# Node rows' products of the gates in three fp32r passes instead of fp32

**Trace summary.** One profiled execution on the slowest core, in us unless ns is written; L12 is line 12 of the kernel. 1 busy time (PEld: TensorE's weight loads), 2 busy tenths in 40 slices (PEclk: granted clock), 3 DMA queues, 4 the chain that ended last, 5 costly groups with the idle time before them and its releaser, 6 DMA issues.

```text
span 1116.5 us, 17521 instructions
## 1 busy us (share of the span) xinstructions
PE 1065.0 (95%) x7382; PEld 881.4 (79%) x7382; DVE 762.4 (68%) x1084; ACT 573.1 (51%) x604; POOL 182.5 (16%) x100
## 2 busy tenths in 40 slices
PE   6999999999999999999999989899999999999987
PEld 5889986545799964547689689758999999999974
DVE  8794755888643168885354665656888888888852
ACT  0433226888433168883243544325666666666630
POOL 3525602555100025551000000000000000000000
PEclk9999999999999999999999999999999999999999
DMA  8142285121044382220244004408777777777720
GB/s 288 13 163 92 86 273 165 58 60 55 4 170 167 123 244 59 58 58 1 85 166 171 32 1 170 166 1 296 255 254 254 243 256 244 255 243 255 245 86 29
DMA packets 82290, 163.18 MB, mean 146 GB/s; under 512 B 4044, under 2 KB 60136, under 8 KB 81918
## 3 DMA queue, kind: packets, MB, share of 16 engines
q1 hardware_dynamic: 80736, 151.86, 40.8%
q0 software_dynamic: 1472, 10.15, 3.4%
HBM read 158.35 MB, written 0.80 MB: 143 GB/s over the span
## 4 chain that ended last, share of the span: by engine, by line
PE 78%; DVE 13%; issue 4%; ACT 2%; DMA 1%; POOL 1%; SPq 0%; DVEq 0%; POOLq 0%; ACTq 0%
PE PS L1044 19%; PE PS L734 7%; PE PS L896 7%; PE PS L750 5%; PE PS L656 4%; PE PS L1027 4%; PE PS L475 4%; PE PS L1058 4%; PE PS L632 3%; PE PS L545 3%; PE PS L488 3%; PE PS L557 3%; PE PS L790 2%; PE PS L961 2%; DVE PRD L1630 1%
## 5 line engine op out<-in xcount | busy, mean ns | idle before, releaser
L1864 DVE TENSOR_TENSOR Wlo<-W,Whi 128x2304 fp32r<-128x2304 f32 x68 | 173.7, 2555 | 43.5 <-ACT Whi L1383 43.5
L1383 ACT CAST Whi<-W 128x2304 fp32r<-128x2304 f32 x68 | 144.5, 2127 | 0.0
L1044 PE MATMUL PS<-Whi,Mhi 128*128 128x384 f32 x408 | 137.9, 338 | 0.0
L1044 PE MATMUL PS<-Wlo,Mhi 128*128 128x384 f32 x408 | 136.5, 334 | 0.0
L1044 PE MATMUL PS<-Whi,Mlo 128*128 128x384 f32 x408 | 136.4, 334 | 0.0
L447 POOL TENSOR_TENSOR PRDP<-arena 128x1024 f32<-128x1024 f32 x48 | 114.6, 2387 | 113.1 <-PE PS L750 84.2
L734 PE MATMUL PS<-QH,SEL 128*128 128x512 f32 x384 | 115.8, 422 | 5.1 <-ACT xT L1223 1.4
L1244 ACT ACTIVATE arena<-PS 128x1024 f32<-128x1024 f32 x96 | 98.5, 1026 | 23.4 <-PE PS L734 23.4
L734 PEld LDWEIGHTS PS<-QH,SEL 128*128 128x128 f32 x384 | 64.8, 188 | 55.0 <-DVE PRD L1630 21.2
L1244 ACT ACTIVATE PS<-PS 128x1024 f32<-128x1024 f32 x96 | 98.0, 1021 | 2.6 <-PE PS L734 2.6
L1044 PEld LDWEIGHTS PS<-Whi,Mlo 128*128 128x128 f32 x408 | 76.7, 188 | 0.0
(11 more groups left out here) (288 smaller groups left out, 2367.5 us busy)
## 6 DMA issues: line engine op xcount, KB each, us to landing
W<-in_L_rel SPq DMA_DIRECT2D x68, 1152.0 KB, 5.6
W<-in_W_rel SPq DMA_DIRECT2D x6, 2304.0 KB, 8.7
W<-in_W SPq DMA_DIRECT2D x6, 2304.0 KB, 8.4
arena<-in_qU SPq DMA_DIRECT2D x96, 128.0 KB, 2.6
W<-in_WqT SPq DMA_DIRECT2D x4, 2304.0 KB, 9.7
W<-in_W_root SPq DMA_DIRECT2D x2, 2304.0 KB, 13.8
W<-in_WgT SPq DMA_DIRECT2D x2, 2304.0 KB, 9.1
QH<-QH POOLq DMA_DIRECT2D x2, 1536.0 KB, 9.9
```

Of the source, the lines that this page charges most:

```text
L1044: mm = pe.matmul(PS[:, 4 + s % 2, 0:HALF], MS[a][mb][:, k, j * P:(j + 1) * P], WS[b][w % 3][:, k, :], start=n == 0, stop=n == 17)
L1383: nc.scalar.copy(WS[0][w % 3][:], W[(FIRST34 + r) % 2][:, :, q * HALF:(q + 1) * HALF]).then_inc(w_hi, 1)
L1864: V.tensor_tensor(WS[1][w % 3][:], W[(FIRST34 + r) % 2][:, :, q * HALF:(q + 1) * HALF], WS[0][w % 3][:].bitcast(F32), ALU.subtract).then_i ...
```

**Timings so far.**

| | before |
|---|---|
| time, median of 3 (us) | 1119.62 |
| all three (us) | 1119.64, 1119.62, 1117.02 |
| profiled execution, time (us) | 1118.25 |
| its span (us) | 1116.5 |
| granted TensorE clock, share of full speed | 0.995 |
| busy PE / DVE / ACT / POOL (us) | 1065.0 / 762.4 / 573.1 / 182.5 |
| chain that ended last: PE / DVE / issue / ACT / DMA / POOL | 78% / 13% / 4% / 2% / 1% / 1% |

**Reference program.**

```python
def _gate(h, q, Wg, bg, Wq, bq):
    h3 = h.reshape(B, N, F)                                   # B = 8, N = 32, F = 768
    hg = jnp.einsum('bnf,gf->bng', h3, Wg[:, :F])             # node rows with Wg: changed
    qg = jnp.einsum('blf,gf->blg', q, Wg[:, F:]) + bg
    attn = jax.nn.sigmoid(hg[:, :, None, :] + qg[:, None, :, :])
    qi = jnp.einsum('bnlf,blf->bnf', attn, q)
    alpha = jax.nn.sigmoid(jnp.einsum('bnf,gf->bng', h3, Wq[:, :F])   # node rows with Wq: changed
                           + jnp.einsum('bnf,gf->bng', qi, Wq[:, F:]) + bq)
    hn = alpha * jnp.tanh(qi) + (1.0 - alpha) * h3
    return hn.reshape(B * N, F)

h = relu(_rgcn(x, W_rel1, W_root1, b1, src, dst, edge_type))   # one root and three relation products
h = _gate(h, query_embs, Wg, bg, Wq, bq)                       # gate of layer g = 0
h = relu(_rgcn(h, W_rel2, W_root2, b2, src, dst, edge_type))
h = _gate(h, query_embs, Wg, bg, Wq, bq)                       # gate of layer g = 1
```

**Change tried.** The four products of the node rows (Wg and Wq's first half, in both gates) are done in three fp32r passes. ScalarE copies hT to the high part TS[0] after all relus, VectorE subtracts to get the low part TS[1], and the weights are split by thirds by ScalarE (into WH) and GpSimd (in place, into WR), as thirds 12 to 23 of the series that the first layer began. The first third of each gate is split ahead of the relus (in the second gate the first two). Reloads of the buffers now wait for the counter of used thirds. WH shares its memory with biasN, so the five bias loads move behind both gates' loops in GpSimd's order, and VectorE's wait for them moves to their first use. Some semaphores are merged with others.

```diff
+def weights_of(w):
+
+    return 1 + w // 3 if w < 18 else 6 + w // 3
...
@@ SyncE
-                elif m in (3, 4, 5, 6):
-                    sp.wait_ge(wr_used, 3 * (m - 2))
+                elif m in (3, 4, 5, 6, 7, 8, 14, 15):
+                    sp.wait_ge(wr_used, 3 * (m - 2 if m < 9 else m - 7))
                     sp.sem_inc(w_used, 1)
...
@@ GpSimd
             for w in range(9, 12):
                 third_lo_first(w)
-            pool.wait_ge(wr_used, 3 * (R3 + 1))
-            for i, n in enumerate(("b_gcn", "L1_b", "L2_b1", "L2_b2", "b_rgcn")):
-                pool.dma_start(biasN[:, i, :], A[n].partition_broadcast(P)).then_inc(small_in, 16)
-
             for g in range(2):
+                for w in range(6 * g + 12, 6 * g + 18):
+                    third_lo_first(w)
                 pool.wait_ge(hg_ready, GATE_B * (g + 1))
                 pool.dma_start(QH[1][64:P], QH[0][64:P]).then_inc(hg_copied, 16)
...
+            pool.wait_ge(wr_used, 24)
+            for i, n in enumerate(("b_gcn", "L1_b", "L2_b1", "L2_b2", "b_rgcn")):
+                pool.dma_start(biasN[:, i, :], A[n].partition_broadcast(P)).then_inc(small_in, 16)
...
@@ TensorE
-                natural3(hT, W[(m0 + 4) % 2], bank=3, first=True, last=True,
-                         ready=lambda j: pe.wait_ge(relu_done, 3 * g + j + 1)).then_inc(w_used, 1)
+
+                def node_part():
+
+                    for q in range(3):
+                        w = 12 + 6 * g + q
+                        pe.wait_ge(wr_ready, w + 1)
+                        Wg = (WH[(w + 1) % 3][:].rearrange("p k c n -> p k (c n)"),
+                              WR[(m0 + 4) % 2][:, :, q * THIRD:(q + 1) * THIRD])
+                        for ks in ((0, 1), (2, 3), (4, 5)) if q == 0 else (range(KC),):
+                            for t in range(NT):
+                                at = 3 * t + q
+                                for k in ks:
+                                    if q == t == 0 and k % 2 == 0:
+                                        pe.wait_ge(hs_ready, 6 * g + k // 2 + 1)
+                                    for a, b in ((0, 0), (1, 0), (0, 1)):
+                                        mm = pe.matmul(PS[:, 3 + at // 2, (at % 2) * THIRD:(at % 2 + 1) * THIRD],
+                                                       TS[a][:, k, t * P:(t + 1) * P], Wg[b][:, k, :],
+                                                       start=k == 0 and a == b == 0 and at in (0, 3, 4),
+                                                       stop=k == KC - 1 and b == 1 and q == 2, skip_group_check=True)
+                        mm.then_inc(wr_used, 1)
+
+                node_part()
...
-                weights(m0 + 5)
-                turned_product(0, hT, W[(m0 + 5) % 2], between=first_sums, bank_sem=hq_done).then_inc(w_used, 1)
+                for q in range(3):
+                    w = 15 + 6 * g + q
+                    pe.wait_ge(wr_ready, w + 1)
+                    Wq1 = (WH[(w + 1) % 3], third_turned(WR[(m0 + 5) % 2], q))
+                    for c in range(2):
+                        first_sums(2 * q + c - 1)
+                        for k in range(KC):
+                            for a, b in ((0, 0), (1, 0), (0, 1)):
+                                mm = pe.matmul(PS[:, q, c * NODES:(c + 1) * NODES], Wq1[b][:, k, c, :], TS[a][:, k, :],
+                                               start=k == 0 and a == b == 0 and c == 0, stop=k == KC - 1 and b == 1 and c == 1,
+                                               skip_group_check=True)
+                    mm.then_inc(wr_used, 1)
...
@@ ScalarE
                         if p < R3:
                             third_hi_turned(3 * p + 4)
+                    third_hi_first(18)
+                    third_hi_first(19)
...
+                def node_high(j):
+
+                    nc.scalar.copy(TS[0][:, 2 * j:2 * j + 2, :], hT[:, 2 * j:2 * j + 2, :]).then_inc(hs_hi, 1)
+
                 if g == 0:
+                    third_hi_first(12)
                     act.wait_ge(relu_bias_in, 48)
                     act.wait_ge(rows_looked, EC // 2)
...
                     ins.then_inc(relu_done, 1)
-                act.wait_ge(w_used, 7 * g + 6)
+                for j in range(3):
+                    act.wait_ge(relu_done, 3 * g + j + 1)
+                    node_high(j)
+                if g == 0:
+                    third_hi_first(13)
+                third_hi_first(6 * g + 14)
+                for w in range(6 * g + 15, 6 * g + 18):
+                    third_hi_first(w)
+                act.wait_ge(wr_used, 6 * g + 15)
                 for b in range(GATE_B):
                     nc.scalar.copy(node_rows(0, b), tiles3(3)[32 * b:32 * b + 32]).then_inc(hg_hi, 1)
...
@@ VectorE
             dve.wait_ge(slot_found, EC)
+            for j in range(3):
+                ks = slice(2 * j, 2 * j + 2)
+                dve.wait_ge(hs_hi, j + 1)
+                V.tensor_tensor(TS[1][:, ks, :], hT[:, ks, :], TS[0][:, ks, :].bitcast(F32), ALU.subtract).then_inc(hs_ready, 1)
...
             for g in range(2):
+                if g == 1:
+                    node_low(6)
                 for b in range(GATE_B):
```

More of the change, by code:

```diff
@@ L87 @@
 EHALF = EC // 2
+ROWS2_SET = 4
 def build(nc, A):
@@ L246, in build @@
         pool_step, consts = sem("pool_step"), sem("consts")
-        rows2_set, bg_hi, bg_ready, half_read = sem("rows2_set"), sem("bg_hi"), sem("bg_ready"), sem("half_read")
+        bg_hi, bg_ready, half_read = sem("bg_hi"), sem("bg_ready"), sem("half_read")
         dve_step = sem("dve_step")
@@ L265, in build @@
         wr_hi, wr_ready, wr_used = sem("wr_hi"), sem("wr_ready"), sem("wr_used")
-        hq_done, hq_copied, aq_done = sem("hq_done"), sem("hq_copied"), sem("aq_done")
+        hq_copied, aq_done = sem("hq_copied"), sem("aq_done")
         h_turned, hN_ready = sem("h_turned"), sem("hN_ready")
@@ L269, in build @@
         gcn_scaled, gcn_sum = sem("gcn_scaled"), sem("gcn_sum")
-        cn_turned, cn_copied, cn_ready = sem("cn_turned"), sem("cn_copied"), sem("cn_ready")
+        cn_turned, cn_copied = sem("cn_turned"), sem("cn_copied")
         rows_done, xT_dve, hT_act, hT_dve, evicted = (sem(n) for n in ("rows_done", "xT_dve", "hT_act", "hT_dve", "evicted"))
@@ L384, in _ @@
             then(nc.gpsimd.memset(ROWS2F[0:1, :], 1.0))
-            nc.gpsimd.memset(ROWS2F[32:33, :], 1.0).then_inc(rows2_set, 1)
-            pool.wait_ge(rows2_set, 1)
+            then(nc.gpsimd.memset(ROWS2F[32:33, :], 1.0))
+            rows2_set = steps[0]
+            assert rows2_set == ROWS2_SET
             then(nc.gpsimd.iota(relid[:], pattern=[[1, R34]], base=0, channel_multiplier=0,
@@ L411, in third_lo_first @@
             def third_lo_first(w):
-                part = third_turned(WR[(1 + w // 3) % 2], w % 3)
+                part = third_turned(WR[weights_of(w) % 2], w % 3)
                 pool.wait_ge(wr_hi, w + 1)
-                nc.gpsimd.tensor_tensor(part, third_turned(W[(1 + w // 3) % 2], w % 3), WH[(w + 1) % 3][:].bitcast(F32),
+                nc.gpsimd.tensor_tensor(part, third_turned(W[weights_of(w) % 2], w % 3), WH[(w + 1) % 3][:].bitcast(F32),
                                         ALU.subtract).then_inc(wr_ready, 1)
@@ L651, in split_product @@
                                     if p == 0:
-                                        pe.wait_ge(hs_ready, k // 2 + 1)
+                                        pe.wait_ge(hs_ready, 3 + k // 2 + 1)
                                     else:
@@ L711, in _ @@
                 pe.wait_ge(dinv_sd, 1)
-                if g:
-                    pe.wait_ge(w_used, m0 + 4)
-                weights(m0 + 4)
                 if g == 0:
                     pe.wait_ge(slot_found, EC)
-                natural3(hT, W[(m0 + 4) % 2], bank=3, first=True, last=True,
-                         ready=lambda j: pe.wait_ge(relu_done, 3 * g + j + 1)).then_inc(w_used, 1)
+                def node_part():
[17 more added lines that the diff above has]
+                node_part()
                 if g == 0:
@@ L1147, in third_hi_first @@
             def third_hi_first(w):
-                m = 1 + w // 3
+                m = weights_of(w)
                 if w % 3 == 0:
@@ L1154, in third_hi_first @@
                 nc.scalar.copy(WH[(w + 1) % 3][:], third_turned(W[m % 2], w % 3)).then_inc(wr_hi, 1)
-            act.wait_ge(rows2_set, 1)
+            act.wait_ge(pool_step, ROWS2_SET)
             nc.scalar.copy(ROWS2[:], ROWS2F[:]).then_inc(bg_hi, 1)
@@ L1225, in _ @@
                 for j in range(2):
-                    act.wait_ge(hq_done, 2 * g + j + 1)
+                    act.wait_ge(wr_used, 6 * g + 16 + j)
                     hq_copy(j)
@@ L1229, in _ @@
                     if c == 2:
-                        act.wait_ge(w_used, 7 * g + 7)
+                        act.wait_ge(wr_used, 6 * g + 18)
                         hq_copy(2)
@@ L1601, in third_lo_turned, with node_low @@
```

(15 more changed lines are left out.)

**Predicted.** TensorE was taken to set the end in both gates, transfers and handovers close behind. First gate -3.0 us, with 1 or more taken back, and second +0.6 gave about -2 us: 1117.6 us, range 1113.8 to 1121.6.

**Outcome.** The edit cost 0.9% of the run time.

| | before | changed |
|---|---|---|
| time, median of 4 (us) | 1118.32 | 1127.87 |
| lowest and highest of 4 | 1116.87 to 1119.64 | 1127.56 to 1130.49 |
| ratio to before, 95% interval | | 1.009 (1.0073 to 1.0107) |
| profiled execution, span (us) | 1116.5 | 1126.1 |
| granted TensorE clock | 0.995 | 0.988 |

The changed kernel is slower by 0.9%, outside the predicted range of 1113.8 to 1121.6 us. The median before is lower than the one above, as a fourth execution, of 1116.87 us, came in. TensorE has less work than before, and GpSimd has 48 us more. VectorE's busy time grew by 20.6 us, though the change gave it only six subtractions, 1.90 us for three.

A forecast was written before the change was run, and what follows sets the result against it.

The forecast's parts named there:

- the last clause on the first gate: First gate: VectorE's copies, running beside GpSimd's splits, may take 1 us or more back from the gain of 3.0 us.
- -3.0 us: First gate: Wg ends 0.9 us later, the 1.3 us wait goes, the Wq product is 2.6 us shorter.
- 0.4 us sooner was forecast: First gate, start of the Wq product: Wg ends 0.9 us later, but the 1.3 us wait for Wq's load goes.
- until the node rows were split, as predicted: After the last relu: TensorE waits for activations, a ScalarE copy and a VectorE subtraction, 2.3 us with handovers.
- Wq's load, freed of the five bias loads: First gate: with the bias loads moved behind the gates, it takes about 9 us instead of 15.89, landing near 156.
- the strongest way to the other side: First gate: Wq's load lands at 162.9 us as before, +2.3 there, more GpSimd stalls in second; 1123.5 us; slower 0.14.
- +0.6 us was forecast: Second gate: Wq's load lands at 388.4 us, is split by 393.5; its product starts 3.2 us later, runs 2.6 shorter.
- four of them could have won 10.4 us: Both gates, four products: three fp32r passes take 12.95 us against 15.54, at most 10.4 us won; little of it expected.

**Why the prediction was wrong.**

The prediction was about -2 us, 1117.6, most likely no change. The kernel took 1127.87 us against 1118.32, 0.9% more.

**The main cause.** In the first gate VectorE's work between on-chip tiles and GpSimd's new splits of the weights take turns, instruction by instruction, instead of running side by side. VectorE makes four copies there that build SEL, the selection matrix of the loop's sums. They took 3.9 us each instead of 0.69 and held VectorE until 171.8 us. Only then could it write the low rows of QH. They were ready at 178.9 us, so TensorE stood for 4.2 us ahead of the loop's first sum and then ran at half clock for 18 matmuls. With nothing altered but these four copies, made by ScalarE, the changed kernel took 1121.3 us: 6.5 of the 9.6 us. The same move in the kernel before, where GpSimd splits nothing there, left its time as it was (ratio 1.0001).

The Trainium skill, "SBUF — State Buffer", section "Who interferes with whom", says that VectorE and GpSimd share one pair of SBUF ports as an exclusive lock: a VectorE copy in a two-port mode and a GpSimd instruction keep each other out for the whole instruction, and a VectorE instruction with two SBUF inputs contends with a GpSimd instruction that reads SBUF. The trace agrees in the durations (0.69 against 3.9 us, one whole third of 3.5 us in between); it does not show which mode a copy ran in. The same section of the Trainium skill says that a VectorE instruction with at most one SBUF input, outside the two-port modes, does not contend, and that ScalarE never waits for another engine. The traces agree: in the second gate of the changed kernel QH's low rows, with one input in PSUM, took 7.12 us for four, as in the kernel before, though GpSimd was splitting until 406.6 us, and ScalarE's copies into SEL took 1.04 us each with and without GpSimd's splits beside them.

**The step that failed** was the last clause on the first gate: that VectorE's copies beside GpSimd's splits "may take 1 or more back" from -3.0 us. The gate came out at +7.1 us, 10.1 us from the forecast. The overlap was seen and priced at about 1 us, but neither of its two effects was followed. The larger one hit VectorE, whose short copies each stood behind a long split, and VectorE's delay passed on to QH's rows, which the first sum needs: 4.2 us of wait and 2.4 us of half clock behind it. The smaller one hit GpSimd. VectorE's two PVAL products (of the tile PCOL, read on-chip with a second input) stretched its thirds 13 and 14 from 3.5 to 5.5 and 6.0 us, so the Wq product began 3.2 us later than before, where 0.4 us sooner was forecast. With one of the two products moved out of the way the Wq product began 1.5 us sooner, and the kernel went from 1121.3 to 1119.6 us. The other product still held third 13 for 2.1 us, which is the rest of these 3.6 us by its duration; no run moved it.

**The clock was left out.** TensorE stood for 2.3 us ahead of each gate's first product, until the node rows were split, as predicted, and behind it the granted clock was 0.50 for some 3.5 us: 18 matmuls took 0.21 us each instead of 0.12. That alone cost next to nothing in the changed kernel, because the next third and the next load came no sooner: with small products filling the wait the clock stayed at 1.00, the first gate's third sum came 0.2 us sooner, and the time was 1129.1 us. The half clock behind the 4.2 us wait did cost: the first sum and the 18 matmuls behind it took 1.19 + 3.84 us, against 0.47 + 2.14 us without it. These 2.4 us are contained in the 6.5.

**Right in the first gate:** Wq's load, freed of the five bias loads, took 8.5 us instead of 15.9 and landed at 155.3 us (about 9 and 156 were forecast), so the strongest way to the other side that was named, a load that lands as late as before, did not happen. The loss came from elsewhere.

**Second gate: right in sum, by terms that were off.** +0.6 us was forecast and 0.6 measured, which is luck. The forecast had the Wq product start 3.2 us later and run 2.6 us shorter. But the Wq product began 1.9 us later than before in its gate, since the load was done 12.3 us behind the relation product and not 13.6; its matmuls took 2.4 us less; 0.8 us were then lost to a wait for QH's rows that had not been forecast, and 0.25 to slower first sums. With only the first gate changed the kernel took 1126.3 us, and its second gate 32.7 us, as in the kernel before.

**Behind the gates,** 1.25 us of the profiled execution's 9.6 came from a fall of the clock near 640 us that is there before the change too and lasted longer. It does not take the change: in the profiled execution of the kernel before with SEL on ScalarE the same fall lasted longer as well, and a second one, from 1080 to 1090 us, too (granted clock 0.66 instead of 0.83), and both of its gates had lost nothing. In the changed kernel with SEL on ScalarE the first of them lasted longer, with the PVAL product moved as well only the second, which cost 1.0 us. So about 1 us of a single execution's time comes and goes with each of these falls. Why is open.

**Why three passes brought nothing at all.** A product of three passes takes 12.95 us of TensorE and an fp32 one 15.54, so four of them could have won 10.4 us, but only while their inputs are there. In the first gate the Wg product was bound by the wait for the split node rows and by GpSimd's thirds, in the second gate the Wq product by its load and two splits in a row. Even with SEL built by ScalarE and the PVAL product moved, the kernel took 1119.6 us, 0.8 above the one before. Its trace stands level with that of the kernel before until 1077 us: 1.05 us won up to the start of the second gate and as much lost in it.

**What to carry to other kernels.**

Before giving an engine new work, list what the other engine of its pair runs in the same stretch, and which operands it reads: on-chip copies and two-input operations of VectorE and whole GpSimd instructions added up here, and the short one paid for the long one. Such waiting showed here as longer instructions and not as idle time, so compare the duration of the same instruction in both traces first. And follow a late engine to its next product: SEL itself was ready 3.1 us before TensorE was, and what came late were the rows of QH that VectorE wrote behind it.

**What the runs showed of the hardware that was not expected.**

A copy of 32 partitions by 1024 elements with fp32 input took 0.69 us alone and 3.9 us beside GpSimd splits of 3.5 us each, four times in a row, one copy per split. A VectorE product of 128x2312 in bf16 took 2.74 us alone and 6.10 us behind a split; where it began 0.4 us ahead of one it took 2.79 us, and the split 5.6. A split took 3.5 us with the transfer engines fully busy, so it was not they that slowed it.

A wait of TensorE of 2.3 us, behind a stretch at full use, was followed by half clock in both gates; in the second it was 0.50 from 386 to 388 us. Stretches of the changed kernel's first gate (us, PE busy, PEld, DVE, ACT, POOL, granted clock, DMA share, GB/s):

```profile
144.00:146.00 2.00, 0.15 (x2) 0.00 (x0) 0.37 (x1) 1.81 (x5) 0.00 (x0) 1.00 0.90 252
146.00:148.00 2.00, 1.53 (x8) 1.56 (x9) 2.00 (x4) 2.00 (x4) 0.00 (x0) 0.67 1.04 236
...
150.00:152.00 2.00, 2.00 (x19) 2.00 (x18) 2.00 (x2) 0.00 (x0) 2.00 (x1) 0.97 1.03 412
```
